# Layer 0 of a graph network: who hands the bond parts to PE, and when the node rows are loaded

**Profile.** How to read it: one execution, slowest core, us unless ns; L and a number is a source line. 1 busy time by engine, 2 the same in 40 slices (tenths; PEclk the granted TensorE clock), 3 DMA queues, 4 the chain that set the end, 5 groups by cost and what they waited for, 6 DMA issues and landing times. The chain is left out here.

```text
span 1864.6 us, 39779 instructions
## 1 busy us (share of the span) xinstructions
PE 1605.3 (86%) x11550; PEld 1302.4 (70%) x11551; DVE 1408.6 (76%) x1644; ACT 1092.1 (59%) x1609; POOL 625.9 (34%) x529
## 2 busy tenths in 40 slices
PE   4287778887999999999999689999999999999674
PEld 3144445555999999999999556666666666666564
DVE  4166667777999999999999367777777677776794
ACT  4011111224999999999999246666666566666561
POOL 0233333000000000000000188888888888886000
PEclk9999899998999999999999689999999999999655
DMA  8598998773000000000000144444444444442000
GB/s 236 145 214 205 210 209 207 157 154 66 1 0 0 0 0 0 0 0 0 0 0 0 41 95 92 103 93 93 93 92 99 85 103 93 93 98 63 1 0 10
DMA packets 191477, 146.76 MB, mean 79 GB/s; under 512 B 151177, under 2 KB 174009, under 8 KB 191442
## 3 DMA queue, kind: packets, MB, share of 16 engines
q1 hardware_dynamic: 103210, 97.22, 21.8%
q0 software_dynamic: 26928, 27.77, 7.6%
q10 hardware_dynamic: 61304, 21.35, 5.3%
HBM read 123.66 MB, written 22.09 MB: 78 GB/s over the span
## 5 line engine op out<-in xcount | busy, mean ns | idle before, releaser
L1116 PE MATMUL src_sums_ps<-src_place,src_masked 125*128 125x400 f32 x3200 | 581.9, 344 | 5.7 <-DVE src_place L1077 5.7
L1116 PEld LDWEIGHTS src_sums_ps<-src_place,src_masked 125*128 125x128 f32 x3200 | 581.6, 188 | 6.5 <-DVE src_masked L1070 6.4
L1360 POOL DMA_INDIRECT node_rows_m<-hidden_table,src_id_m x400 | 526.4, 1316 | 122.1 <-issue 114.8
L1381 DVE TENSOR_SCALAR pick_m<-index_m,consts_sb 128x1000 fp32r<-128x1000 int16 x550 | 428.0, 829 | 183.4 <-PE gather_ps_m L1512 171.2
L1512 PE MATMUL gather_ps_m<-pick_m,pair_parts 128*128 128x500 f32 x1300 | 389.2, 415 | 9.0 <-DVE pick_m L1381 9.0
L810 DVE SCALAR_TENSOR_TENSOR product_m<-near_m,consts_sb,spread_ps_m 128x1000 f32<-128x1000 uint8 x200 | 246.7, 1255 | 148.6 <-PE spread_ps_m L854 101.3
L1038 ACT ACTIVATE src_place<-node_iota,src_quarter_col 125x800 fp32r<-125x800 int16 x300 | 287.8, 960 | 52.2 <-PE src_sums_ps L1116 51.5
L1077 DVE TENSOR_SCALAR src_place<-node_iota,src_quarter_col 125x800 fp32r<-125x800 int16 x500 | 298.8, 631 | 10.0 <-PE src_sums_ps L1116 2.7
L1512 PEld LDWEIGHTS gather_ps_m<-pick_m,pair_parts 128*128 128x128 f32 x1300 | 223.9, 190 | 95.6 <-issue 45.4
L1044 ACT ACTIVATE src_place<-src_place 125x800 fp32r<-125x800 f32 x300 | 247.6, 857 | 0.0
L854 PE MATMUL spread_ps_m<-bonds_m,spread_close_sb 128*128 128x500 f32 x400 | 153.0, 467 | 103.7 <-DMA bonds_m<-bond_parts_dram 97.3
(11 more groups left out here) (139 smaller groups left out, 1373.6 us busy)
## 6 DMA issues: line engine op xcount, KB each, us to landing
table_rows_m<-edge_table ACTq DMA_DIRECT2D x400, 32.0 KB, 3.3
table_rows_m<-edge_table SPq DMA_DIRECT2D x400, 32.0 KB, 3.1
bonds_m<-bond_parts_dram SPq DMA_DIRECT2D x50, 250.0 KB, 3.7
near_m<-near_table SPq DMA_DIRECT2D x50, 250.0 KB, 3.9
index_m<-row_table SPq DMA_DIRECT2D x50, 250.0 KB
bond_m<-bond_parts_dram SPq DMA_DIRECT2D x100, 125.0 KB
bond_m<-bond_parts_dram SPq DMA_DIRECT2D x200, 62.5 KB
mask_m<-half_table SPq DMA_DIRECT2D x100, 125.0 KB, 3.1
```

The source lines that it names most:

```text
L1116: last = nc.tensor.matmul(sums_ps[:, a, b, 0:HALF_QUARTER], masked[:, slot, t, 2 * a:2 * a + 2, :].rearrange("p q c -> p (q c)"), place[:, ...
L1360: pool.indirect_dma_start(node_rows[:, slot, t, :], None, hidden_table, bass.IndirectOffsetOnAxis(src_id[:, at:at + 1], 0)).then_inc(rows_ ...
L1381: nc.vector.tensor_scalar(pick[:, pick_slot(h), :], index[:, slot, :], node_id[:, h:h + 1], None, ALU.is_equal).then_inc(pick_ready, 1)
```

**Timings so far.**

| | before |
|---|---|
| median of three runs | 1864.2 us (1862.55 to 1867.42) |
| the profiled execution's own time | 1866.22 us, span 1864.6 us |
| busy over the span | PE 86%, DVE 76%, ACT 59%, POOL 34% |
| layer 0, first spread to last | 80.5 to 439 us |
| one product of DVE (two per super) | 1255 ns |
| chunk on GpSimd: copy, subtraction, issue of one transfer | 600, 1253, about 600 ns |
| `bonds` load, issue to landing | 3.7 us (median) |
| PE waiting for `bonds` to land, times up to 480 us | 97.3 us in 32 waits, the first 44.3 us |

**Computes.**

```python
def _L0_gnn_ref(atom_features, bond_features, pair_indices, kernel, bias):
    edge_mats = (bond_features @ kernel + bias).reshape(e, d, d)
    neighbors = atom_features[pair_indices[:, 1]]
    transformed = jnp.einsum('eij,ej->ei', edge_mats, neighbors)
    return jax.ops.segment_sum(transformed, pair_indices[:, 0], num_segments=n_atoms)
def _L1_gnn_ref(y, ex, W1, b1, W2, b2, src, dst):
    feat = jnp.concatenate([y[src], ex], axis=1)
    m = jax.nn.relu(feat @ W1.T + b1)
    ...
edge_index_t = jnp.stack([src, dst], axis=1)
x = _layernorm(x + _L0_gnn_ref(x, edge_attr_16, edge_index_t, L0_gnn_kernel, L0_gnn_bias), axis=-1)
x = _layernorm(x + _L1_gnn_ref(x, edge_attr_16, L1_gnn_W1, L1_gnn_b1, L1_gnn_W2, L1_gnn_b2, src, dst), axis=-1)
```

**Change tried.** GpSimd now loads a chunk as 64 rows (four supers of 16 features) of 1000, from a second layout of the bond features, splits it in a tile with two halves, and sends the parts of each super from there to PE's tile `bonds`, as soon as PE has spread the super that held the slot four supers before. The stores to `bond_parts_dram` stay, but nothing in layer 0 reads them. All 100 supers go this way (25 chunks), so the early split in the preparation is gone. DVE fills `bonds` with ones once. The loads of `node_iota` and `node_feats` are issued at the end of the preparation, and are waited for at the end of layer 0. Two constants of the host follow the new order of rows.

```diff
# preparation, sync
                 sp.dma_start(rows_i[:, 0, :], by_prep(dst_rows)).then_inc(rows_loaded, 16)
+                sp.dma_start(starts[:, :], span_starts.partition_broadcast(PREP)).then_inc(rows_loaded, 16)
                 sp.dma_start(rows_i[:, 1, :], by_prep(src_rows)).then_inc(rows_loaded, 16)
-                sp.dma_start(starts[:, :], span_starts.partition_broadcast(PREP)).then_inc(rows_loaded, 16)
...
-                sp.wait_ge(early_split, 2)
-                sp.dma_start(by_segment(bond_parts_dram[0:BOND, 0:EARLY]), early_high[:, :].bitcast(F32)).then_inc(early_stored, 16)
-                sp.dma_start(by_segment(bond_parts_dram[BOND:, 0:EARLY]), early_low[:, :].bitcast(F32)).then_inc(early_stored, 16)
-                sp.dma_start(node_iota[:, :], node_row.partition_broadcast(EDGE_TILE)).then_inc(nodes_loaded, 16)
-                sp.dma_start(node_feats[:, :, :], x_nodes).then_inc(nodes_loaded, 16)
                 sp.wait_ge(halves_ready, 2)
                 for side in range(2):
                     for half in range(HALVES):
                         sp.dma_start(by_prep(half_table[side, half, :]), halves[:, side, half, :]).then_inc(rows_stored, 16)
-                sp.wait_ge(early_stored, 32)
                 sp.wait_ge(rows_stored, 16 * (3 + 2 * HALVES))
-                sp.wait_ge(nodes_loaded, 32)
+                sp.dma_start(node_iota[:, :], node_row.partition_broadcast(EDGE_TILE)).then_inc(nodes_loaded, 16)
+                sp.dma_start(node_feats[:, :, :], x_nodes).then_inc(nodes_loaded, 16)
# preparation, gpsimd and scalar
-                pool.wait_ge(early_split, 1)
-                nc.gpsimd.tensor_tensor(early_low[:, :], early_whole[:, :], early_high[:, :], ALU.subtract).then_inc(early_split, 1)
...
-                act.dma_start(early_whole[:, :], by_segment(bond_rows[:, 0:EARLY])).then_inc(early_loaded, 16)
-                act.wait_ge(early_loaded, 16)
-                nc.scalar.activation(early_high[:, :], early_whole[:, :], ACT.Copy).then_inc(early_split, 1)
# layer 0, sync
-                if not early(s, EARLY_SUPERS) and pair == 0:
-                    sp.wait_ge(chunk_stored, s * (32 // CHUNK_SUPERS) - 32 * (EARLY_SUPERS // CHUNK_SUPERS - 1))
-                    sp.sem_inc(slot_free, 1)
-                if first_use(s):
-                    sp.wait_ge(ones_set, 2)
...
-                sp.dma_start(bonds[0:SPLIT * BOND, pair, :, :].rearrange("b s e -> b (s e)").bitcast(F32), bond_parts_dram[:, bass.ds(start, 2 * SUPER)]).then_inc(bond_loaded[pair], 16)
# layer 0, vector
+            nc.vector.memset(bonds[:, :, :].bitcast(F32), 1.0).then_inc(ones_set, 1)
# layer 0, tensor
-                pe.wait_ge(bond_loaded[slot // 2], rounds(s, slot) * 16)
+                pe.wait_ge(bond_loaded[slot], rounds(s, slot) * 16)
# layer 0, gpsimd
-            nc.gpsimd.memset(bonds[:, :, :, :].bitcast(F32), 0.0).then_inc(ones_set, 1)
-            pool.wait_ge(ones_set, 1)
-            nc.gpsimd.memset(bonds[SPLIT * BOND:SPLIT * BOND + 1, :, :, :].bitcast(F32), 1.0).then_inc(ones_set, 1)
...
+                pool.dma_start(chunk_whole[:, :], bond_supers[bass.ds(i * CHUNK_ROWS, CHUNK_ROWS), :]).then_inc(chunk_loaded, 16)
+            def split(i, half):
+                high, low = chunk_parts[:, half, 0, :], chunk_parts[:, half, 1, :]
                 pool.wait_ge(chunk_loaded, i * 16 + 16)
-                wait(pool, chunk_stored, i * 32)
+                if not early(i, 2):
+                    pool.wait_ge(chunk_stored, i * 16 * SPLIT - 16 * SPLIT)
...
+                nc.gpsimd.tensor_copy(high, chunk_whole[:, :]).then_inc(high_done, 1)
...
+                nc.gpsimd.tensor_tensor(low, chunk_whole[:, :], high, ALU.subtract).then_inc(low_done, 1)
...
+            def hand_out(i, half):
+                for slot in range(CHUNK_SUPERS):
+                    rows = slice(slot * BOND, (slot + 1) * BOND)
+                    if not early(i, 1):
+                        pool.wait_ge(spread_done, (i * CHUNK_SUPERS + slot - TABLE_SLOTS + 1) * CLOSE_CHUNKS)
+                        pool.sem_inc(chunk_free, 1)
+                    elif slot == 0:
+                        pool.wait_ge(ones_set, 1)
+                    pool.dma_start(bonds[0:SPLIT * BOND, slot, :].bitcast(F32), chunk_parts[rows, half, :, :].bitcast(F32)).then_inc(bond_loaded[slot], 16)
+            def store(i, half):
+                for part in range(SPLIT):
+                    pool.dma_start(bond_parts_dram[part * BOND:(part + 1) * BOND, bass.ds(i * CHUNK, CHUNK)].rearrange("b (s e) -> s b e", e=SUPER),
+                                   chunk_parts[:, half, part, :].bitcast(F32)).then_inc(chunk_stored, 16)
+            def body(i, half, more=True):
+                split(i, half)
+                if more:
+                    load(i + 1)
+                hand_out(i, half)
+                store(i, half)
             load(0)
+            body(0, 0)
+            body(1, 1)
+            with pool.Fori(1, BOND_CHUNKS // 2) as r:
+                body(r * 2, 0)
+                body(r * 2 + 1, 1)
+            body(BOND_CHUNKS - 1, 0, more=False)
+            pool.wait_ge(chunk_stored, 16 * SPLIT * BOND_CHUNKS)
```

More of the change, by code:

```diff
@@ L50 @@
 BONDS_AT = (48, 64, 0, 96)
-EARLY_SUPERS = 8
-BOND_SEGMENTS = 8
 EPS = 1e-5
@@ L78, in paired_loop, with gnn_program @@
         body(r * 2 + 1, 1)
-def gnn_program(nc, x_nodes, src_rows, dst_rows, src_cols, dst_cols, bond_rows, w1_node, consts, shapes,
+def gnn_program(nc, x_nodes, src_rows, dst_rows, src_cols, dst_cols, bond_rows, bond_supers, w1_node, consts, shapes,
                 node_row, x_tiles, node_kernel, span_starts, out):
@@ L139, in gnn_program @@
     is_near = sb(top, "is_near", [1, 1], I32)
+    nodes_loaded = sem("nodes_loaded")
     w1_node_parts = sb(top, "w1_node_parts", [128, SPLIT, 128], F32R)
@@ L206, in gnn_program @@
         STORE_TILES = 5
[L207 to L210, removed]
         shapes_sb = sb(ctx, "shapes_sb", [128, shapes.shape[1]], F32)
@@ L219, in gnn_program @@
         cols_loaded = sem("cols_loaded")
-        nodes_loaded = sem("nodes_loaded")
         consts_loaded = sem("consts_loaded")
@@ L234, in gnn_program @@
         prep_step = sem("prep_step")
[L235 to L239, removed]
         by_prep = lambda row: row.rearrange("(q c) -> q c", q=PREP)
@@ L462, in sync_part @@
             store_last_bonds(sp)
+            sp.wait_ge(nodes_loaded, 32)
         def vector_part(dve):
@@ L496, in step @@
                 dve.wait_ge(pairs_made, made[0])
+            dve.wait_ge(nodes_loaded, 32)
             make_pairs(step, nc.vector)
@@ L681, in message_stage @@
         index_loaded = [sem(name(f"index_loaded{i}")) for i in range(2)]
-        bond_loaded = [sem(name(f"bond_loaded{i}")) for i in range(2)]
+        bond_loaded = [sem(name(f"bond_loaded{i}")) for i in range(TABLE_SLOTS)]
         bond_stored = [sem(name(f"bond_stored{i}")) for i in range(2)]
@@ L727, in message_stage @@
         CHUNK = CHUNK_SUPERS * SUPER
-        BOND_CHUNKS = (SUPERS - EARLY_SUPERS) // CHUNK_SUPERS
+        BOND_CHUNKS = SUPERS // CHUNK_SUPERS
+        CHUNK_ROWS = CHUNK_SUPERS * BOND
         table_rows = sb(ctx, name("table_rows"), [128, TABLE_SLOTS, PIECES, CLOSE_CHUNKS, D], F32)
@@ L731, in message_stage @@
         near = sb(ctx, name("near"), [128, TABLE_SLOTS, SUPER], U8)
[L732 to L736, removed]
+        bonds = sb(ctx, name("bonds"), [128, TABLE_SLOTS, SUPER], F32R)
+        chunk_whole = sb(ctx, name("chunk_whole"), [CHUNK_ROWS, SUPER], F32)
+        chunk_parts = sb(ctx, name("chunk_parts"), [CHUNK_ROWS, 2, SPLIT, SUPER], F32R)
         table_loaded = [sem(name(f"table_loaded{i}")) for i in range(TABLE_SLOTS)]
@@ L744, in message_stage @@
         chunk_stored = sem(name("chunk_stored"))
-        chunk_ready = sem(name("chunk_ready"))
         chunk_free = sem(name("chunk_free"))
@@ L800, in body @@
                 load_rows(sp, mybir.EngineType.SP, s, slot, SYNC_PIECES)
-            fourfold_loop(sp, body, first=EARLY_SUPERS // TABLE_SLOTS)
+            fourfold_loop(sp, body)
+            sp.wait_ge(nodes_loaded, 32)
         def vector_close(dve):
+            nc.vector.memset(bonds[:, :, :].bitcast(F32), 1.0).then_inc(ones_set, 1)
             def body(s, slot):
@@ L844, in scalar_close @@
                 load_rows(act, mybir.EngineType.Activation, s, s, SCALAR_PIECES)
-            fourfold_loop(act, body, last=EARLY_SUPERS // TABLE_SLOTS)
+            fourfold_loop(act, body)
             copy_sent(SUPERS - 2, 0)
@@ L854, in spread @@
                     last = nc.tensor.matmul(spread_ps[:, SUPER_GROUPS * c + k, 0:GROUP], spread_close_sb[:, c, :],
-                                            bonds[:, slot // 2, slot % 2, k * GROUP:(k + 1) * GROUP], start=True, stop=True)
+                                            bonds[:, slot, k * GROUP:(k + 1) * GROUP], start=True, stop=True)
                 last.then_inc(spread_done, 1)
@@ L887, in body @@
```

(35 more changed lines are left out.)

**Estimate beforehand.** It took transfers to bound layer 0 while chunks ran, then a chain of PE, VectorE and loads. Layer 0 -14, preparation -6, first spread +4 made -16 us: 1848 us from 1864, range 1826 to 1868.

**After the run.** The edit cost 4.5% of the run time.

| | before | changed |
|---|---|---|
| median | 1864.9 us (1862.55 to 1867.42) | 1950.3 us (1945.07 to 1952.47) |
| ratio | 1 | 1.0454, 95% interval 1.0428 to 1.0479 |
| span of the profiled execution | 1864.6 us | 1949.6 us |
| layer 0, first to last spread of PE | 80.5 to 438.9: 358.4 us | 75.05 to 527.8: 452.8 us |
| granted clock, mean over the span | 0.937 | 0.910 |

The kernel became 4.5% slower. All of it lies in layer 0: PE's first spread starts 5.5 us earlier, its last one 88.9 us later.

The account below looks back on a forecast made before the run.

Parts of the forecast that it names:

- the price of a chunk's transfers: Layer 0: 3.4 us of DMA time per chunk, 0.85 per super, with bytes nearly the same; 3.11 us of transfers per super.
- 14 us of gain (18 by the sum): Layer 0: the stage falls from 360 to 342 us, 18 us less, of which the forecast counted 14.
- the prediction's sum: Layer 0: 3.11 us of transfers per super, at a share of 0.91 3.42 us, so 342 us for the stage.
- the premise that transfers bound this stage: Layer 0 with chunks: transfers set the pace, 3.71 us per super at a DMA share of 0.91.
- The preparation: Before layer 0: its end, 69.9 us, comes about 10 us earlier, less 4 us for issuing node loads: 6 us gained.
- the way to the first spread: Start of layer 0: load, split, two issues and landing take 15 us instead of 10.6, so 4 us later.
- The named way to be slower: Layer 0: GpSimd's serial chain, about 12 us, outlasts PE's four to five supers in hand; about 1885 us; slower 0.16.

**Why the prediction was wrong.**

It forecast 1848 us; the change takes 1950.3 us, 4.5% more than before.

**The main cause: the form of the stores to `bond_parts_dram`.** The diff says that the stores are kept, and their bytes are. But their target is now cut as 4 x 16 x 1000 where it was 8 x 16 x 500. After each pair of such stores the queues of ACT and SP were slow to issue their table loads: ACT's issues near a store took 107 us more than at their plain rate, 10 us before. ACT issues loads and copies PE's results in one order, so its copies came late, and PE waited 115.3 us for them (5.7 us before). With the same bytes stored in four transfers of 16 rows per chunk instead of two of 64, and nothing else altered, the changed kernel took 1848.05 us instead of 1950.3; with the stores left out, 1842.6 us; and the new chunk form, its load and split included, put without the rest into the kernel before made that one 52 us slower (1918.5 us).

**Why the form matters.** In the kernel before with 64-row chunks, turning only the order of the target's dimensions from 4 x 16 to 16 x 4 took the time from 1918.5 to 1852.6 us. Each transfer raises its semaphore 16 times, and the 32 increments of a chunk's two stores come in two groups with 4 in front (20 by 3.9 us after the first store's issue, 12 from 6.4 to 10.4 us in the changed kernel), evenly with 16 in front. Each store with 4 in front also has 96 packets of 8 bytes beside its 32 of 8000 bytes, and with 16 in front none. An inference from these counts: a store with 4 in front puts its data on 4 DMA engines, the second store on 4 others, and the second one's empty increments queue behind the data of the first, 4 + 4 + 4 = 12 late ones. These engines then, still by inference, hold up the packets of the table loads, while the mean share drops to 0.38 to 0.61. The Trainium skill says the same of the number of engines ("DMA: Bandwidth & Descriptors", section "Why a DMA increments its semaphore by 16 and not by 1"): the largest number up to 16 that divides the first dimensions of both sides, so 4, 8 and 16 for these forms. The packet counts agree with it for all three. If fewer engines cost more, the times should fall in this order, and they do: 1918.5 us for 4, 1864.9 for 8, 1852.6 for 16. But only the step from 4 to 16 is a test of it. The kernel with 8 in front has 128 rows of 2000 bytes, another load and a shorter split, and the excess of ACT's issues after its stores is no larger than with 16 (10.2 and 11.3 us). That ACT's and SP's issue slows down after such stores, at a mean share of about a half, is what the traces show; which engines are full then the records do not tell, and how it comes about inside the queues stays open, as does whether the heaped data or the small packets (9 ns each by the median) hold the loads up. The number of packets in all is not the reason: it is 191477 in the kernel before and in its version with 4 in front.

**The step that failed** is the price of a chunk's transfers. The prediction priced them by mean DMA busy time alone, 3.4 us per chunk as in the kernel before, spread evenly over the supers, on the ground that the bytes stay nearly the same. That made 3.11 us of DMA time per super, 3.42 us per super at a share of 0.91, and 14 us of gain (18 by the sum) in layer 0. What a store does to the issue of other queues was put at nothing. Measured were 3.50 us of DMA time per super (0.77 x 4.54), not far off, but 4.54 us per super, and layer 0 became 94.4 us longer (358.4 to 452.8). A mean busy share over 16 engines says nothing of how a single transfer is laid over them; that had to be read from the form in the diff.

With the stores cut so that 16 stands in front, layer 0 took 348.5 us (342 by the prediction's sum), at 3.47 us per super (3.42) and a DMA share of 0.93 (0.91). That kernel's 1848.05 us is the predicted 1848 to the digit, which is partly luck: layer 0 gave 9.9 us, not 14, and the earlier first spread 6.7 us, not 2. Nor do the runs bear out the premise that transfers bound this stage. Without any stores the DMA time fell to 2.92 us per super (0.85 x 3.44), which at a share of 0.91 would be 3.21 us per super, yet the stage still took 3.44.

**The preparation** came out better than forecast, and the start worse. The prediction had the start of layer 0 6 us earlier and the way to the first spread 4 us longer; it was about 15 us earlier (70 to 55) and 9.5 us longer (10.6 to 20). The half tables were issued in 2.01 us instead of 9.93, and issuing the node loads took 0.63 us, not the 4 us forecast. The net, 5.5 us for 2, was small in any case. The wait for the chunk's first load was 8.06 us, not 5.65, while the node loads and 16 table loads were under way at the same time; whether they slowed it was not tried.

**The named way to be slower** was that GpSimd's serial chain would let PE wait for its bond parts. That is not what happened: PE waited for a hand-out once, 44.0 us at the start, and GpSimd waited 224.6 us for PE instead. The slowdown was of another kind, and the time lies far above the 1885 us put on that risk.

**A second, smaller loss** rides on the first: the granted clock in layer 0 was 0.93 and 0.95 in the two stretches before and 0.82 after the change. After PE had stood idle to 318.35 us the same two matmuls took 0.79 us instead of 0.39, the granted clock being 0.50, the 1.2 GHz level, from 319 to 321 us. With the blocking gone the clock was 0.97 in 80 to 340 us. PE's records split the 94 us: the same matmuls of layer 0 kept it busy for 328.1 us instead of 288.9, 39 us more, and it stood idle between them for 125.1 us instead of 69.8, 55 us more. The first part goes with the lower clock, the second is waiting. Against the same kernel with 16 in front, a pair of stores with 4 in front cost 4.2 us of layer 0 in the changed kernel (104.3 us over 25 pairs) and 2.9 us in the kernel before (413.9 less 348.1 us, over 23 pairs); why these differ was not tried.

**What to carry to other kernels.**

When a transfer's layout changes, its bytes aren't its price: look at the first dimension of both sides, and try 16 there, as in the two kernels here that lost the stall, or cut the transfer until it is so. Idle time that a view puts down to "issue", with single issues of loads many times their plain length and a DMA share of about a half at that moment, was the sign here; look at which transfer was issued just before the stall. The word "issue" alone is not the sign: ACT's idle time under it is still 209.2 us without any stores. A transfer that nobody waits for can still hold up everyone else's.

**What was not expected of the hardware.**

One badly laid pair of stores, 250 KB each, slowed the issue on two other queues to as much as 3.8 us for one load (longest single issue 3.77 us on ACT and 3.84 us on SP, against 0.34 us as a rule). And the kernel before had some room: with chunks of 64 rows and the target of its stores cut as 16 x 4 x 1000 instead of 8 x 16 x 500 it took 1852.6 us, a ratio of 0.9947 (0.9928 to 0.9967). As the chunk's load and split changed with it, and the excess of ACT's issues after stores did not shrink (10.2 and 11.3 us), that gain is not shown to be the stores'.
